# Turning the inverse softmax sums by a transpose, and projecting two query chunks with one matmul

**Profile.** One profiled execution on the slowest core, in us unless ns is written; L12 is line 12 of the kernel. 1 busy time (PEld: TensorE's weight loads), 2 busy tenths in 40 slices (PEclk: granted clock), 3 DMA queues, 4 the chain that ended last, 5 costly groups with the idle time before them and its releaser, 6 DMA issues. The chain is left out here.

```text
span 1075.4 us, 14418 instructions
## 1 busy us (share of the span) xinstructions
PE 801.3 (75%) x4856; PEld 376.8 (35%) x4856; DVE 823.5 (77%) x905; ACT 617.2 (57%) x981; POOL 383.5 (36%) x184
## 2 busy tenths in 40 slices
PE   3399948999667878999668678999757767627676
PEld 1167725655311214655411214655511211111111
DVE  1265526677899985596899996596899997789997
ACT  5199717777654534769755544768844443354442
POOL 2000000000378860000188780000176783038785
PEclk9599989998888899999988899999968788758889
DMA  6700160001720340000640070000550000064000
GB/s 240 185 31 31 35 143 1 1 2 41 264 109 29 86 101 22 2 1 2 249 162 15 33 168 20 1 2 1 193 199 1 1 1 20 0 235 156 0 0 20
DMA packets 28795, 75.30 MB, mean 70 GB/s; under 512 B 2736, under 2 KB 8880, under 8 KB 28464
## 3 DMA queue, kind: packets, MB, share of 16 engines
q1 hardware_dynamic: 28720, 74.35, 21.6%
HBM read 57.56 MB, written 16.78 MB: 69 GB/s over the span
## 5 line engine op out<-in xcount | busy, mean ns | idle before, releaser
L672 ACT ACTIVATE bank<-shared,minus_a 128x512 f32<-128x512 f32 x256 | 176.4, 691 | 197.1 <-DVE conv L1270 126.9
L948 PE MATMUL bank<-probs,par 128*32 128x512 f32 x512 | 228.8, 670 | 31.1 <-POOL probs L499 30.8
L499 POOL TENSOR_TENSOR probs<-conv,c_rep 128x1024 f32<-128x1024 f32 x84 | 198.0, 2361 | 106.3 <-DVE conv L1270 96.5
L1078 DVE TENSOR_REDUCE neg_max<-bank 128x1 f32<-128x1024 f32 x128 | 156.0, 1220 | 86.4 <-PE bank L790 85.7
L597 ACT ACTIVATE probs<-bank,neg_max 128x1024 f32<-128x1024 f32 x128 | 144.5, 1129 | 69.4 <-DVE neg_max L1078 67.4
L586 ACT ACTIVATE shared<-bank 128x512 f32<-128x512 f32 x256 | 139.5, 602 | 62.4 <-PE bank L808 62.2
L510 POOL TENSOR_TENSOR u<-dt,xc 128x1024 f32<-128x1024 f32 x4 | 10.8, 2698 | 444.8 <-DVE dt L1227 444.8
L808 PE MATMUL bank<-par,probs 128*128 128x128 f32 x1024 | 135.0, 275 | 10.8 <-ACT shared L586 10.6
L808 PEld LDWEIGHTS bank<-par,probs 128*128 128x128 f32 x1024 | 118.8, 142 | 40.8 <-ACT shared L586 9.6
L789 PE MATMUL bank<-shared 128*128 128x512 bf16 x256 | 99.7, 389 | 31.8 <-DMA shared<-parts_dram 26.9
L1243 DVE TENSOR_TENSOR t_buf<-shared,bank 128x1024 f32<-128x1024 f32 x96 | 114.9, 1197 | 3.9 <-DMA shared<-scan_dram 3.0
(11 more groups left out here) (154 smaller groups left out, 952.3 us busy)
## 6 DMA issues: line engine op xcount, KB each, us to landing
shared<-scan_dram SPq DMA_DIRECT2D x64, 512.0 KB, 7.6
shared<-parts_dram SPq DMA_DIRECT2D x64, 256.0 KB, 7.9
parts_dram<-bc_work SPq DMA_DIRECT2D x16, 384.0 KB, 2.6
scan_dram<-dt SPq DMA_DIRECT2D x8, 512.0 KB, 4.6
scan_dram<-u SPq DMA_DIRECT2D x8, 512.0 KB, 4.9
shared<-raw_dram SPq DMA_DIRECT2D x1, 3392.0 KB, 13.5
x_in<-x_dram SPq DMA_DIRECT2D x4, 512.0 KB, 6.2
out_dram<-u SPq DMA_DIRECT2D x4, 512.0 KB, 2.9
```

Of the source, the lines that this page charges most:

```text
L499: pool.tensor_tensor(weighted[:, n % 3, :], states[n % 3], c_rep[:, q, :], ALU.mult).then_inc(weighted_ready.sem, 1)
L672: act.activation(decay[(2 * n + m) % 3], replica[:, hf, 0, t, m * HALF:(m + 1) * HALF], ACT.Exp, scale=minus_a[:, tile * QUADS + q:tile * ...
L948: last = pe.matmul(y_acc[m][t * 32:(t + 1) * 32, :], sum_states, weighted[:, n % 3, m * HALF:(m + 1) * HALF], start=False, stop=(q == QUAD ...
L1078: dve.tensor_reduce(neg_max[:, s:s + 1], flat(scores[s % 2]), AX.X, ALU.max, negate=True).then_inc(max_ready.sem, 1)
```

**Timings so far.**

- median of three executions: 1074.77 us (1074.76 to 1074.88)
- the profiled execution: 1077.18 us, its span 1075.4 us
- PE busy in the span: 801.3 us (75%)
- DVE busy: 823.5 us (77%)
- ACT busy: 617.2 us (57%)
- POOL busy: 383.5 us (36%)
- turn of the inverse sums (L832), PE: 15.6 us, 64 passes for 32 chunks
- output projection (L837), PE: 13.4 us, 64 passes for 32 chunks
- bias and input added (L1108), DVE: 32 instructions, median 344 ns

**Task.**

```python
def _L0_conv_ref(x, w_qkv, w_out, b_out):
    b, c, h, w = x.shape
    n = h * w
    qkv = jnp.einsum('oc,bchw->bohw', w_qkv, x)
    q, k, v = jnp.split(qkv, 3, axis=1)
    ...
    q = q * SCALE
    sim = jnp.einsum('bhdi,bhdj->bhij', q, k)
    attn = jax.nn.softmax(sim, axis=-1)
    out = jnp.einsum('bhij,bhdj->bhid', attn, v)
    out = out.transpose(0, 1, 3, 2).reshape(b, HEADS * DIM_HEAD, h, w)
    out = jnp.einsum('oc,bchw->bohw', w_out, out) + b_out[None, :, None, None]
    return out
...
x = x + _L0_conv_ref(_gn(x), L0_conv_w_qkv, L0_conv_w_out, L0_conv_b_out)
x = x + _L1_conv_ref(_gn(x), L1_conv_weight)
x = x + _L2_conv_ref(_gn(x), L2_conv_weight1, L2_conv_weight2)
x = x + _L3_conv_ref(_gn(x), ...)   # state-space scan
```

**Modification.** The product of the repeated inverse sums with the unit matrix becomes a transpose. `attn` holds two chunks; the output projection and the addition of bias and input run once for an even and the following odd chunk, 256 columns wide, in the slots in which the odd chunk had them. The semaphore steps of the even chunks lose the two places, and the waits go to the steps that are left.

```diff
--- before.py
+++ after.py
@@ -138,7 +138,7 @@
         row_inv = sb("row_inv", [128, UNITS])
         inv_rep = sb("inv_rep", [128, HEADS, DH])
         inv_cols = sb("inv_cols", [128, 128])
-        attn = sb("attn", [128, 128])
+        attn = sb("attn", [128, 256])
         a_small = sb("a_small", [128, 4])
 
 
@@ -210,9 +210,9 @@
         probs_ready = steps("probs_ready", range(UNITS))
         turned = steps("turned", range(2 * UNITS))
         turn_taken = steps("turn_taken", [(s, g) for s in range(UNITS) for g in range(2)])
-        heads_ready = steps("heads_ready", [(c, n) for c in range(CHUNKS) for n in ("pv", "inv", "proj")])
+        heads_ready = steps("heads_ready", [(c, n) for c in range(CHUNKS) for n in ("pv", "inv", "proj")[:2 + c % 2]])
         inverse = steps("inverse", [(c, n) for c in range(CHUNKS) for n in ("inv", "rep")])
-        heads_taken = steps("heads_taken", [(c, n) for c in range(CHUNKS) for n in ("cols", "attn", "res")])
+        heads_taken = steps("heads_taken", [(c, n) for c in range(CHUNKS) for n in ("cols", "attn", "res")[:2 + c % 2]])
 
 
 
@@ -813,7 +813,7 @@
                     pe.wait_ge(turn_taken.sem, turn_taken.at(j, (c * HEADS + heads[-1], 1)))
                     if c >= 1 and heads[0] == 0:
 
-                        pe.wait_ge(heads_taken.sem, heads_taken.at(j, (c - 1, "res")))
+                        pe.wait_ge(heads_taken.sem, heads_taken.at(j, (c - 1, "attn" if c % 2 else "res")))
                     for k in range(CHUNKS):
                         for h in heads:
                             last = pe.matmul(heads_out[h * DH:(h + 1) * DH, 0:128], v_t[:, k, h * DH:(h + 1) * DH],
@@ -829,12 +829,12 @@
                     last.then_inc(heads_ready.sem, 1)
 
                     pe.wait_ge(inverse.sem, inverse.at(j, (c, "rep")))
-                    pe.matmul(heads_out[:, 128:256], inv_rep[:, :, :].rearrange("p h d -> p (h d)"), ident,
-                              start=True, stop=True).then_inc(heads_ready.sem, 1)
-                if s >= 8 and (s - 8) % HEADS == 0:
+                    pe.transpose(heads_out[:, 128:256], inv_rep[:, :, :].rearrange("p h d -> p (h d)"),
+                                 ident).then_inc(heads_ready.sem, 1)
+                if s >= 12 and (s - 12) % (2 * HEADS) == 0:
                     c = (s - 8) // HEADS
                     pe.wait_ge(heads_taken.sem, heads_taken.at(j, (c, "attn")))
-                    pe.matmul(heads_out[:, 256:384], p("w_out"), attn[:, :], start=True, stop=True).then_inc(heads_ready.sem, 1)
+                    pe.matmul(heads_out[:, 256:512], p("w_out"), attn[:, :], start=True, stop=True).then_inc(heads_ready.sem, 1)
 
             def g_hop(j, hop):
                 def step(ins):
@@ -1095,17 +1095,17 @@
                     dve.wait_ge(heads_ready.sem, heads_ready.at(j, (c, "inv")))
                     dve.tensor_copy(inv_cols[:, :], heads_out[:, 128:256]).then_inc(heads_taken.sem, 1)
                     dve.wait_ge(heads_taken.sem, heads_taken.at(j, (c, "cols")))
-                    if c >= 1:
+                    if c >= 2 and c % 2 == 0:
                         dve.wait_ge(heads_ready.sem, heads_ready.at(j, (c - 1, "proj")))
-                    dve.tensor_tensor(attn[:, :], heads_out[:, 0:128], inv_cols[:, :], ALU.mult).then_inc(heads_taken.sem, 1)
-                if s >= 8 and (s - 8) % HEADS == 0:
+                    dve.tensor_tensor(attn[:, c % 2 * 128:c % 2 * 128 + 128], heads_out[:, 0:128], inv_cols[:, :], ALU.mult).then_inc(heads_taken.sem, 1)
+                if s >= 12 and (s - 12) % (2 * HEADS) == 0:
                     c = (s - 8) // HEADS
                     dve.wait_ge(heads_ready.sem, heads_ready.at(j, (c, "proj")))
-                    if c == 0 and not is_first(j):
+                    if c == 1 and not is_first(j):
 
                         dve.wait_ge(x_again_loaded, 16)
-                    cols = slice(c * 128, (c + 1) * 128)
-                    dve.scalar_tensor_tensor(x_res[:, cols], heads_out[:, 256:384], p("b_out"), x_in[:, cols],
+                    cols = slice((c - 1) * 128, (c + 1) * 128)
+                    dve.scalar_tensor_tensor(x_res[:, cols], heads_out[:, 256:512], p("b_out"), x_in[:, cols],
                                              ALU.add, ALU.add).then_inc(heads_taken.sem, 1)
 
             def g_first_sum(j):
```

**Forecast.** PE was taken to set the pace in each image's attention; 1.5 + 0.56 - 0.3 = 1.8 us an image, 7 us for four, counted at half to two thirds, about 3.8 us, gave 1071.0 us, range 1067.0 to 1074.6 us.

**Outcome.** The edit hardly moved the run time (-0.35%).

| | before | after |
|---|---|---|
| median of 22 executions | 1074.84 us | 1071.42 us |
| spread | 1072.58 to 1083.0 us | 1069.65 to 1075.19 us |
| the profiled execution, its span | 1077.18, 1075.4 us | 1070.30, 1068.5 us |

The ratio is 0.9965 with a 95% interval of 0.9952 to 0.9979: the change saves 3.4 us by the medians, 3.8 us by the ratio, with 2.3 to 5.2 us in the interval. The two profiled executions differ by 6.9 us, twice that; what the rest of it is, is told further down.

What follows compares the result with a forecast made beforehand.

Steps and rivals of the forecast that it cites:

- The sum behind the forecast: Over each image's attention: 1.5 + 0.56 - 0.3 = 1.8 us saved an image, 7 us for four.
- That PE sets the pace in the attention: In each image's attention PE is busy 45.79 of 50 us; its savings should mostly come off the end.
- The turn: 0.19 us a chunk: Turning the inverse sums by transpose takes 0.13 instead of 0.32 us, saving 0.19 us a chunk, 1.5 us an image.
- 0.14 us a pair: One output projection of 256 columns takes about 0.50 us against 0.64 us for two, saving 0.14 us a pair.
- every second such wait gone: Ahead of the output projection, every second wait of PE for DVE's product goes, 0.16 us in the row read.
- That DVE's additions count for nothing: DVE merges two additions of 0.34 us into one of about 0.48 us; not being the limit, it counts nothing.
- a gain of 0.56 us in each of the four: One projection for two chunks saves PE 0.14 us a pair, 0.56 us in each image's attention.
- The longer end of each image: Last projection and addition about 0.18 + 0.13 us longer, next layer's first sum waiting: up to 0.3 us lost an image.
- That half to two thirds of the sum would reach the end: Part of the 7 us falls where PE waits for DVE's hops anyway; half to two thirds counted, about 3.8 us.

**Why the time came out as forecast, and which steps did not.**

The kernel went from 1074.84 to 1071.42 us (ratio 0.9965, 0.9952 to 0.9979); 1071.0 us was forecast, with a range of 1067.0 to 1074.6 us. The main cause of the gain is the turn of the inverse sums, one for each chunk of 128 queries: as a transpose it takes one pass of PE instead of two, and from its start to the next matmul's it is 165 ns instead of 325 ns. Where PE sets the pace this moves each chunk forward by 0.16 to 0.17 us. The turn alone gave 2.4 us (ratio 0.9977, 0.9959 to 0.9996). The pair alone, one projection and one addition for two chunks, gave nothing that its time could show (1.0002, 0.9984 to 1.0020). The sum behind the forecast was not right in its terms: the turn and the projection were put too high, and the cut by half that followed brought the total near. That it came out within 0.4 us is in part luck.

- **That PE sets the pace in the attention held, with an exception told below.** PE is busy 45.8 of 50 us there before and after, and time added to PE at that place came out at the end: with four more products in each chunk, 30 us of PE, the kernel took 21 to 22.5 us more, and with four more transposes, 14 us of PE, 12 to 13 us more. As many instructions with half the passes cost a little over half, so passes are what is paid for.
- **The turn: 0.19 us a chunk was forecast, 0.16 us measured.** The forecast took a transpose at 0.13 us, from eight in a row, and so left out what one alone pays before its pass: five transposes in a row take 0.60 us, one 0.165 us, so a further one costs 0.109 us and the first 0.056 us more. Of the 0.16 us, 0.11 us is the pass that is gone (passes of a product in a row start 0.112 us apart), and 0.05 us is the shorter way through the first one: its weight load is recorded with 138 ns instead of 186 ns.
- **The projection is the step that failed: 0.14 us a pair was forecast, 0.01 us measured.** The forecast said that the projection has the shape of the turn and so costs the same 0.32 us. A projection that waits for nothing costs 0.22 us in the kernel before, because its weight load starts 0.11 us ahead of it, while the matmuls ahead still run; the turn stands behind a wait, its load starts only with it (464.33 and 472.19 us are the starts of the two matmuls), and lies open:

```profile
464.22 0.30 PEld L837 LDWEIGHTS bank<-attn,par 128*128 128x128 f32 x2
```

```profile
472.18 0.30 PEld L832 LDWEIGHTS bank<-par,inv_rep 128*128 128x128 f32 x2 [0.20 <-issue]
```

Two projections were 0.44 us and the wide one is 0.43 us. The place at which the forecast read its row was one of the four in the kernel where PE stands idle for DVE's product ahead of the projection. There one projection does cost 0.32 us, and the wide one 0.54 us, as much as 0.32 and 0.22 us for the two that it replaces. The forecast had every second such wait gone; all four are still there after the change, 1.2 us in all, before and after.
- **That DVE's additions count for nothing, because DVE is not the limit, held in the sum and not in its reason.** In the second half of each later image copies by DVE that PE waits for, or the next row maximum, stand directly behind these additions. With the pair alone the even chunk's addition that is gone there gives 0.26 us, and two wider ones cost 0.13 us each, which comes to nothing. What stays is 0.22 us an image at one more place, the size of one projection taken off PE. The first image loses 0.20 us by the pair. The forecast had a gain of 0.56 us in each of the four.
- **The longer end of each image, up to 0.3 us, was forecast, and little of it reaches the end.** The last addition does come later, by 0.34 us with the pair alone (its end after the start of the last row maximum: 11.05 instead of 10.71 us in the second image). In the second and the third image the scan that follows starts as before (12.24 us after that row maximum; with the turn at 12.08 us): DVE's wait of 0.41 us for ACT ahead of the scan takes the delay up and shrinks to 0.06 us. In the last image that wait was 0.37 us, and the scan starts 3.68 us after the last turn with the pair alone and 3.57 us before: 0.11 us come through. In the first image what stands behind the addition comes later too, but PE then waits for a DMA, before as after:

```profile
151.87 0.61 PE L789 MATMUL bank<-shared 128*128 128x512 bf16 x1 [10.84 <-DMA shared<-parts_dram]
```

- **That half to two thirds of the sum would reach the end is not settled by the times.** Of the 32 turns, 29 got shorter by 0.16 us, and the one at the end of the first image stands ahead of that wait for the DMA. In one chunk of each of the three later images nothing is gained, since PE's next matmul waits for ACT's SiLU. Timeline before and after:

```profile
485.91 0.49 PE L832 MATMUL bank<-par,inv_rep 128*128 128x128 f32 x2
...
486.65 0.68 PE L897 MATMUL bank<-xc,par 128*104 128x512 f32 x1 [0.26 <-ACT xc L638]
```

```profile
480.52 0.33 PE L832 MATMUL bank<-par,inv_rep 128*128 128x128 f32 x1
...
481.26 0.68 PE L897 MATMUL bank<-xc,par 128*104 128x512 f32 x1 [0.41 <-ACT xc L638]
```

In both it is 0.74 us from the turn to the next matmul, and the wait behind the turn grew from 0.26 to 0.41 us: there the gain turned into a wait. The 28 turns that are left make 28 x 0.16 = 4.5 us. The 3.4 to 3.8 us measured for the whole change are 76 to 84% of that, but the interval, 2.3 to 5.2 us, goes from half to more than all, and the turn alone gave 2.4 us, about half. The traces speak for the larger share: within the chunks the whole 0.16 us reaches the next one, and of four more transposes, 28 x 0.44 = 12.3 us, 12.0 to 12.8 us came out. So the forecast's 7 us, cut to about half, and a true sum of some 4.5 us, cut by less, met at nearly the same time.

The change as a whole came out at 0.9965 and the turn alone at 0.9977; whether the pair adds anything is not settled by these intervals. The traces give it 3 x 0.22 us in the later images, less 0.20 us in the first and 0.11 us at the end of the last: 0.35 us in all.

The two profiled executions differ by 6.9 us, 3.1 us more than the ratio gives. Much of the surplus lies where the granted clock differs between the two traces. Before (the clock is the third number from the end):

```profile
237.00:247.50 10.50, 9.66 (x47) 5.14 (x46) 7.21 (x12) 9.61 (x18) 0.00 (x0) 1.00 0.01 2
247.60:254.30 6.70, 6.70 (x46) 3.76 (x48) 4.26 (x6) 3.96 (x7) 0.00 (x0) 0.50 0.00 0
393.00:416.00 23.00, 18.17 (x61) 6.27 (x61) 12.48 (x15) 3.56 (x5) 2.32 (x2) 0.93 0.07 26
```

and after:

```profile
248.30:251.70 3.40, 3.40 (x48) 2.92 (x50) 3.40 (x4) 2.45 (x5) 0.00 (x0) 0.50 0.00 0
390.00:411.00 21.00, 16.35 (x57) 5.64 (x57) 12.10 (x15) 3.56 (x5) 2.31 (x2) 1.00 0.08 29
739.90:743.20 3.30, 3.30 (x15) 2.06 (x14) 2.29 (x3) 1.48 (x2) 0.00 (x0) 0.50 0.00 0
```

The stretch at half clock at 247 us lasts 6.7 us before and 3.4 us after, and the kernel after gains 2.0 us on the other between two chunks just there. At 393 us the clock was 0.93 before and 1.00 after, and it gains 1.6 us. The stretch at 740 us exists only after, and costs it 1.25 us of its lead. That makes 2.3 of the 3.1 us. Nothing ties these places to the edit, but that they have nothing to do with it is argued, not shown: the trace with the turn alone has such a stretch elsewhere (0.60 from 498 to 501 us), and executions of one kernel spread over 5.5 us after the change and 10.4 us before.

**What to carry to other kernels.**

A float32 product with the unit matrix that only turns a tile is better a transpose where PE sets the pace: one pass instead of two, worth 0.16 us here each time; one wide matmul instead of two narrow ones saves PE nothing where the columns, not the instructions, are what it spends its time on. The price of a matmul is read from start to next start at a place where nothing waits, and for each instruction by itself: two of the same shape cost 0.22 and 0.32 us here, by whether their weights could be loaded ahead. For a gain of a third of a per cent, read the drift of a repeated event from chunk to chunk, not the difference of two spans, and read it over all chunks: the pair shows nothing in chunks 1 to 4 and 0.22 us behind them. That an engine has 12 of 50 us to spare doesn't tell that none of its instructions is waited for.

**What the runs showed of the hardware.**

- In a row, a further product of 128 x 128 with 128 columns of float32 costs 0.223 us (two passes that start 0.112 us apart), a further transpose 0.109 us: 2.0 times. (Four products ahead of the transpose add 0.94 us, since the first of them also pays the longer way through its first pass.) The Trainium skill, "TensorE: Matmul & The Clock Gate", section "Terms", calls the transpose mode four times faster for FP32; at this size the runs show 2.0, and the measurement decides.
- The record of a transpose lasts 0.27 to 0.33 us while the next one starts 0.11 us later. The Trainium skill, "TensorE: Matmul & The Clock Gate", "Part 4: PE-mode transpose", gives about 275 ns for one of 128 x 128 (bf16) in a kernel's context, most of it access latency; the traces' records of float32, 272 to 273 ns in a row and 327 to 335 ns for one alone, are near it, and their distance of starts shows that in a row only 0.11 us of it is paid.
- PE's granted clock fell to 0.5, which is 1.2 GHz, for stretches of 3.3 to 6.7 us in the midst of the attention. PE was busy in 9.66 of the 10.5 us ahead of the one shown of before. They came at other places in other traces of nearly the same program, and single traces differed by 1 to 3 us for each.
- The 16 transfers of `parts_dram` at the end of the first image, for whose last one PE waits, took 22.4 us from the first issue to the last landing in the trace of before and 19.8 us in that of the turn alone: single traces differ by this too.
